# Attention projections reordered, first attention operands loaded during the projections, softmax reciprocals spread by small products

**Trace summary.** The page is one execution under the profiler, slowest core; times in us unless marked ns, Lnnn a source line. Parts: engine busy times, 40 slices in busy tenths (PEclk is TensorE's granted clock), DMA queues, the critical chain, the costliest instruction groups (busy, mean ns, idle before and its releaser), DMA issues. The chain is left out here.

```text
span 1258.0 us, 20626 instructions
## 1 busy us (share of the span) xinstructions
PE 1068.5 (85%) x6955; PEld 748.6 (60%) x6960; DVE 903.9 (72%) x1889; ACT 666.7 (53%) x1142; POOL 126.5 (10%) x107
## 2 busy tenths in 40 slices
PE   4999999499999999999999999699999957623108
PEld 4788777366666666666666666467888823311007
DVE  7345741498888988888888888546633346689998
ACT  4223310388888888888888888412311155533214
POOL 3110200000000000000000000000112045134300
PEclk9999999699999999999999999899999989855559
DMA  4677931841122222222211221454130000000003
GB/s 185 238 268 257 391 107 57 227 150 36 42 55 63 63 63 63 63 58 63 52 43 35 62 64 43 175 192 140 52 134 0 1 1 0 12 1 0 0 1 134
DMA packets 55626, 112.86 MB, mean 90 GB/s; under 512 B 7788, under 2 KB 21228, under 8 KB 55452
## 3 DMA queue, kind: packets, MB, share of 16 engines
q1 hardware_dynamic: 54988, 111.73, 28.6%
q10 hardware_dynamic: 528, 0.52, 0.1%
q0 software_dynamic: 64, 0.00, 0.0%
HBM read 83.99 MB, written 27.26 MB: 88 GB/s over the span
## 5 line engine op out<-in xcount | busy, mean ns | idle before, releaser
L655 ACT ACTIVATE b_Pr<-b_Sc,b_mins 128x1024 f32<-128x1024 f32 x256 | 295.3, 1153 | 93.1 <-PE b_psT L621 70.1
L707 DVE CUSTOM_DVE_ANT_0 b_Sc<-b_psS,b_mbias 128x1024 f32<-128x1024 f32 x256 | 312.3, 1220 | 28.0 <-PE b_psS L571 27.9
L621 PE MATMUL b_psT<-b_ident,b_Pr 128*128 128x128 f32 x2048 | 321.7, 280 | 0.6
L621 PEld LDWEIGHTS b_psT<-b_ident,b_Pr 128*128 128x128 f32 x2048 | 235.4, 141 | 140.4 <-issue 97.6
L716 DVE COPY b_PT<-b_psT 128x512 f32<-128x512 f32 x256 | 176.9, 691 | 42.7 <-PE b_psT L621 40.1
L571 PE MATMUL b_psS<-b_Ks,b_Qs 128*128 128x512 f32 x512 | 183.3, 439 | 16.4 <-DMA b_Qs<-QLd 13.6
L585 PE MATMUL b_psO<-b_PT,b_Vs 128*32 128x256 f32 x2048 | 162.1, 390 | 1.3 <-DVE b_PT L716 0.9
L663 ACT COPY b_PT<-b_psT 128x512 f32<-128x512 f32 x256 | 145.5, 569 | 13.8 <-PE b_psT L621 13.2
L571 PEld LDWEIGHTS b_psS<-b_Ks,b_Qs 128*128 128x128 f32 x512 | 78.2, 193 | 28.5 <-issue 24.4
L270 PE MATMUL a_psM<-XTh,WTh 128*128 128x512 f32 x192 | 76.0, 396 | 3.6 <-DVE WTl L345 3.6
L270 PE MATMUL a_psM<-XTl,WTh 128*128 128x512 f32 x192 | 75.5, 393 | 0.0
(11 more groups left out here) (221 smaller groups left out, 1698.1 us busy)
## 6 DMA issues: line engine op xcount, KB each, us to landing
a_xn<-in_ctx_turned SPq DMA_DIRECT2D x16, 512.0 KB, 3.4
XS<-in_ctx SPq DMA_DIRECT2D x16, 512.0 KB, 5.8
b_Qs<-QHd SPq DMA_DIRECT2D x30, 256.0 KB, 4.6
b_Qs<-QLd SPq DMA_DIRECT2D x30, 256.0 KB, 5.4
XS<-in_x SPq DMA_DIRECT2D x8, 512.0 KB, 9.1
a_wst<-in_L_xattn_w_q SPq DMA_DIRECT2D x8, 512.0 KB, 5.0
Q2d<-a_q SPq DMA_DIRECT2D x16, 256.0 KB, 4.7
QHd<-a_oh SPq DMA_DIRECT2D x16, 256.0 KB, 4.1
```

Source lines behind the costliest of these rows:

```text
L621: last_t = pe.transpose(psT[:, f, t, :], Pr[:, k % 2, kt * P:(kt + 1) * P], ident[:])
L655: act.activation(Pr[:, k % 2, :], Sc[:, k % 4, :], ACT.Exp, bias=mins[:, k % 4:k % 4 + 1], scale=-1.0, accum_out=sums[:, u, j:j + 1]).then ...
L707: dve.tensor_tensor_reduce(out=Sc[:, k % 4, :], in0=psS[:, k % 2, :], in1=mbias[:, qt, :], scale=1.0, scalar=3.4e38, op0=ALU.add, op1=ALU.min,
```

**Starting point.**

| what | number |
| --- | --- |
| median of the runs | 1259.8 us |
| the profiled execution, its time and its span | 1259.68 us, 1258.0 us |
| TensorE (PE) busy | 1068.5 us, 85% of the span |
| VectorE, ScalarE, GpSimd busy | 903.9, 666.7, 126.5 us |
| 50 to 100 us (stage A) | PE busy 50.00 us with 222 matmuls, granted clock 1.00 |
| 200 to 225, 225 to 250 us | PE busy 20.51 and 11.33 us, granted clock 1.00 and 0.59 |
| 300 to 700 us (stage B) | PE busy 399.55, VectorE 351.60, ScalarE 327.60 of 400 us |
| split of a tile into its low part on VectorE (L345) | 1.21 to 1.26 us each |
| one step of stage B without an extra product (517.70 to 519.75 us) | 2.05 us |

**Computes.**

```python
query = q @ w_q.T        # q = layernorm(x)            (2, 512, 1024), 32 heads of 32
key   = k @ w_k.T        # k = ctx_4096                (2, 1024, 256), 8 groups of 32
value = v @ w_v.T        # v = ctx_4096
scores = einsum('bghnd,bgsd->bghns', query, key) / D_HEAD ** 0.5
scores = where(mask, scores, finfo.min)
attention = softmax(scores, axis=-1)
out = einsum('bghns,bgsd->bghnd', attention, value)
x = x + out.reshape(b, n, D_MODEL) @ w_out.T
# then a linear layer with low-rank updates, a quantised product with ctx_4096,
# and a layer with 50 Sinkhorn iterations
```

**Patch.** Stage A now takes keys and values of batch 0, queries, values and keys of batch 1, in this order. The context comes laid out by feature tile, so that the first four products can be accumulated one feature tile at a time as tiles arrive; the token tiles are loaded behind it, and normalised and turned between the four products of the values. The tiles XS and XTh outlive stage A, and stage B puts its scores, probabilities, queries, keys and values into them. When the queries are done and stored, the operands of the first two pairs are loaded into XTh while batch 1's values and keys are formed; the mask is loaded earlier. The last stores of stage A are waited for in stage B. Stage B converts a quarter of the mask on VectorE and the rest on GpSimd. The probabilities have four buffers in place of two. The reciprocals are no longer turned and copied: sixteen products with a broadcast column as weights and the identity as moving operand spread them. One identity matrix serves all stages.

```diff
+class Handover:
+    def __init__(self, nc, right, stack):
+        self.XS = right.enter_context(nc.sbuf_tensor("XS", [P, NT, D], F32, side="right"))
+        self.XTh = right.enter_context(nc.sbuf_tensor("XTh", [P, KT, TOK], F32R, side="right"))
+        self.Qs = self.XTh[:, 0:4, :].rearrange("p (u a) (b q) -> p u (a b) q", u=2, q=S)
+        self.Ks = self.XTh[:, 4:6, :]
+        self.Vs = self.XTh[:, 6, 0:2 * NK * DH].bitcast(F32).rearrange("p (u k d) -> p u k d", u=2, k=NK)
+        self.mk8 = self.XS[:, NT - 1, :].bitcast(U8).rearrange("p (t k) -> p t k", t=QT)
...
+    def load_scores(self, sp, QHd, QLd, KHd, KLd, bg, u):
+        for s4, src in enumerate((QHd, QLd, QHd, QLd)):
+            sp.dma_start(self.Qs[s4 * DH:(s4 + 1) * DH, u, :, :].bitcast(F32),
+                         src[ds(bg, 1)].rearrange("a (h d) q -> d (a h) q", h=HPG)).then_inc(self.qkv_in[u], 16)
+        for s4, src in enumerate((KHd, KHd, KLd, KLd)):
+            sp.dma_start(self.Ks[s4 * DH:(s4 + 1) * DH, u, :].bitcast(F32),
+                         src[ds(bg * DH, DH), :]).then_inc(self.qkv_in[u], 16)
+    def load_values(self, sp, Vd, bg, u):
+        sp.dma_start(self.Vs[:, u, :, :].rearrange("p k d -> p (k d)"),
+                     Vd[ds(bg, 1)].rearrange("a p n -> p (a n)")).then_inc(self.qkv_in[u], 16)
...
+        NW = 2 * KVT + KT + 2 * KVT
+        K0, V0, Q0 = 0, KVT, 2 * KVT
+        V1, K1 = Q0 + KT, Q0 + KT + KVT
+        M_Q, M_V1, M_K1 = 2 * Q0, 2 * V1, 2 * K1
...
+            for c in range(2):
+                load_q2(c)
+            sp.wait_ge(turned, NT)
+            for k in range(2):
+                load_ctx1(k)
+            for t in range(KT):
+                load_w(Q0 + 2 + t)
+                if t + 2 < KT:
+                    load_ctx1(t + 2)
+                load_q2(t + 2)
+                if t == 1:
+                    store_values(0)
+                store(M_Q + 2 * t)
+                store_q2(t)
+                store(M_Q + 2 * t + 1)
...
+            sp.wait_ge(mm_done, M_V1)
             for u in range(2):
...
+                sp.wait_ge(stored[u], 32 * (KVT + KT))
+            sp.wait_ge(v_stored, 16)
             for u in range(2):
...
+                hand.load_scores(sp, QHd, QLd, KHd, KLd, u, u)
+                hand.load_values(sp, Vd, u, u)
+            load_w(NW - 2)
+            for c in range(KT, 2 * KT):
+                m = M_V1 + c - KT
+                if c + 2 < 2 * KT:
+                    load_q2(c + 2)
+                if m == M_V1 + 2:
+                    load_w(NW - 1)
+                store_q2(c)
+                if m == M_K1:
+                    store(m)
+                if m == M_K1 + 1:
+                    store_values(1)
+                    store(m)
+            for m in range(M_K1 + 2, M_K1 + 4):
+                store(m)
...
+            def turn_x(t):
+                pe.wait_ge(xn_ready, t + 1)
+                if t >= 2:
+                    pe.wait_ge(x_split, t - 1)
+                turn(xn[:, t % 2, :], t)
...
+            def first_keys():
+                LATE = KT - 3
+                pe.wait_ge(mm_free, 4)
+                for k in range(LATE):
+                    pe.wait_ge(c_split, k + 1)
+                    for w in range(KVT):
+                        pe.wait_ge(w_split, w + 1)
+                        for a, b in ((WTh, CTh), (WTh, CTl), (WTl, CTh)):
+                            for n in range(2):
+                                pe.matmul(psM[:, 2 * w + n, :], a[:, w, k, :], b[:, k, n * HALF:(n + 1) * HALF],
+                                          start=(k == 0 and a is WTh and b is CTh), stop=False)
+                for w in range(KVT):
+                    for k in range(LATE, KT):
+                        pe.wait_ge(c_split, k + 1)
+                        for a, b in ((WTh, CTh), (WTh, CTl), (WTl, CTh)):
+                            for n in range(2):
+                                mm = pe.matmul(psM[:, 2 * w + n, :], a[:, w, k, :], b[:, k, n * HALF:(n + 1) * HALF],
+                                               start=False, stop=(k == KT - 1 and a is WTl))
+                    mm.then_inc(mm_done, 2)
+            first_keys()
             pe.wait_ge(setup, 3)
-            for t in range(NT):
-                pe.wait_ge(xn_ready, t + 1)
-                turn(xn[:, t % 2, :], t - 1 if t >= 2 else None, t % 2)
-            with pe.Fori(0, KT // 2) as j:
-                for u in range(2):
-                    query_step(pe, product, j * 2 + u, u)
-            for what, i, n in order:
-                if what == "mm":
-                    ctx_tiles = NK if kv_rows(i)[0] == 0 else 2 * NK
-                    pe.wait_ge(split, max(TURN_W[i], TURN_C[ctx_tiles - 1]) + 1)
-                    m = 2 * i + n
-                    pe.wait_ge(mm_free, m + 1)
-                    mh, ml = (CTh, CTl) if kv_rows(i)[0] == 0 else (XTh, XTl)
-                    product(i % 2, mh, ml, n, m % 4)
-                elif what == "v":
-                    pe.wait_ge(mm_free, 4 + 2 * i + 2)
-                    turn(vT, n - 1, n % 2)
+            for i in range(4):
+                product(2 * V0 + i, CTh, CTl)
+                turn_x(2 * i)
+                turn_x(2 * i + 1)
+            turn_v(0)
+            for m in range(M_Q, M_V1):
+                if m == M_Q:
+                    pe.wait_ge(x_split, NT // 2)
+                elif m == M_Q + 1:
+                    turn_v(1)
+                    pe.wait_ge(x_split, NT)
+                product(m, XTh, XTl)
+            pe.wait_ge(c_split, 2 * KT)
+            for m in range(M_V1, 2 * NW):
+                product(m, CTh, CTl)
...
+            def ctx_lo(i):
+                k = i % KT
+                dve.wait_ge(c_hi, i + 1)
+                lo_part(CTl[:, k, :], CTh[:, k, :], XS[:, k, :] if i < KT else xn[:, k % 2, :], c_split)
...
+            ctx_lo(0)
+            weights_lo(0)
+            weights_lo(1)
+            for k in range(1, KT):
+                ctx_lo(k)
+            moments(0)
+            moments(1)
+            norm_scales(0)
+            weights_lo(2)
+            store_lo(0)
+            store_lo(1)
+            norm_scales(1)
+            moments(2)
+            weights_lo(3)
+            store_lo(2)
+            store_lo(3)
+            norm_scales(2)
+            moments(3)
+            moments(4)
+            norm_scales(3)
+            keep_product(2 * V0)
+            tokens_lo(0)
+            tokens_lo(1)
+            norm_scales(4)
+            moments(5)
+            keep_product(2 * V0 + 1)
+            weights_lo(4)
+            tokens_lo(2)
+            tokens_lo(3)
+            norm_scales(5)
+            moments(6)
+            moments(7)
+            norm_scales(6)
+            norm_scales(7)
+            dve.wait_ge(par, 32)
+            dve.reciprocal(qinv[:], qs[:, 0:1]).then_inc(par_ready, 1)
+            tokens_lo(4)
+            tokens_lo(5)
+            tokens_lo(6)
+            tokens_lo(7)
+            keep_values(0)
...
+        PR = 4
+        PARTS = (slice(0, NK // 2), slice(NK // 2, NK))
...
+        Sc = hand.XS[:, 0:4, :]
+        Pr = hand.XS[:, 4:4 + PR, :]
...
-            for s4, src in enumerate((KHd, KHd, KLd, KLd)):
-                sp.dma_start(Ks[s4 * DH:(s4 + 1) * DH, 0, :].bitcast(F32), src[0:DH, :]).then_inc(first_in, 16)
-            for heads, done in ((slice(0, 1), first_in), (slice(1, HPG), qkv_in[0])):
-                for s4, src in enumerate((QHd, QLd, QHd, QLd)):
-                    sp.dma_start(Qs[s4 * DH:(s4 + 1) * DH, 0, heads, :].bitcast(F32),
-                                 src[0].rearrange("(h d) q -> d h q", h=HPG)[:, heads, :]).then_inc(done, 16)
-            load_values(0, 0)
-            load_scores(1, 1)
-            load_values(1, 1)
             start_early_loads(sp)
+            for u in range(2):
+                sp.wait_ge(hand.stored[u], 32 * (KT + B * KVT))
+                sp.wait_ge(hand.q2_stored[u], 16 * NK)
+            sp.wait_ge(hand.v_stored, 16 * B)
...
-            def turn_rec(bg, u):
+            def spread_rec(bg, u):
                 pe.wait_ge(rec_ready, bg + 1)
                 pe.wait_ge(O_kept, bg + 1)
                 for qt in range(QT):
-                    last = pe.transpose(psO[0:HPG, u, qt * P:(qt + 1) * P], rec[:, u, qt * HPG:(qt + 1) * HPG],
-                                        ident[:])
-                last.then_inc(rec_turned, 1)
-            def spread_rec(bg, u):
-                pe.wait_ge(recT_ready, bg + 1)
-                pe.matmul(psO[:, u, :], headsel[:], recT[:], start=True, stop=True).then_inc(spread, 1)
+                    for h in range(HPG):
+                        one = rec[:, u, qt * HPG + h:qt * HPG + h + 1].to_broadcast([P, DH])
+                        last = pe.matmul(psO[h * DH:(h + 1) * DH, u, qt * P:(qt + 1) * P], one, ident[:],
+                                         start=True, stop=True)
+                last.then_inc(spread, 1)
...
```

(179 more changed lines are left out.)

412 lines of the change are left out of this document (157 added, 255 removed).

**Effect.** Faster: a run takes 3.0% less time than it did.

The kernel takes 1222.68 us after the change (median of four runs, 1221.92 to 1225.38), against 1260.76 us before (median of four, 1259.29 to 1262.26). The ratio is 0.9702, with a 95% interval from 0.9681 to 0.9723: 38 us, or 3.0%, less. One run of the kernel before, among the seven made beside the first four experiments, took 2693.39 us, with the chip in its slower state, and no ratio counts it.

What follows compares the result with a forecast made beforehand. The prediction took TensorE to bound the projections and the attention's steady part. Gains of 21 (projections), 3 (tail), 9.5 (attention's start), 2 (spreading) and 1 us (identity), about 36, gave 1223 us, range 1211 to 1239.

Steps and rivals of the forecast that it cites:

- TensorE bounds the projections, so an earlier start moves their end: Stage A: TensorE the bound once running; first keys can start near 9 us instead of 32.5 us.
- the 65: Stage A: the time in us near which the query products would begin.
- The last projection matmul at about 199 us, 21 us gained: End of stage A's matmuls: near 199 us instead of 219.8, 21 us gained.
- the forecast's 134: Stage A, in us: from the queries' start near 65 us to the last matmul near 199 us.
- TensorE hardly waits in the projections before the change: Stage A before the change: from 32.5 to 219.8 us TensorE hardly waits; 768 matmuls need 173 us.
- The tail of stage A, 3 us: Last matmul to stage A's close, 8.5 us before: it waits for no store, 3 us gained.
- The attention's start, 9 to 10 us: Stage B's start: operands present, fifth mask step after 8 to 9 us instead of 18.2, 9 to 10 us gained.
- The spreading, 0 to 4 us: Stage B's reciprocals: sixteen short products cost about the same as the old two-pass product and turn, 0 to 4 us gained.
- Four probability buffers give nothing: Stage B's steady part: TensorE is busy throughout, so four probability buffers give nothing.
- The way to slower, short products in line at 6.2 us a pair, about 1298 us: Stage B's spreading: products don't overlap, 6.2 us a pair instead of 1.4, adding 77 us; slower by over 0.2%: chance 0.03.

Runs made afterwards that it cites:

- the first four experiments: Kernel after with, in turn: old spreading 1235.47 us; two probability buffers 1225.59; first keys awaiting the whole context 1236.33; first operands loaded at the attention's start 1228.67.

**Why the prediction was right, and where its parts were not.**

The main cause of the measured 38 us is the earlier start of the projections: their last matmul ends 14.7 us earlier. The cheaper spreading of the reciprocals comes second with 9.8 us (7.7 in the middle of the attention, 2.1 at its end), and the readiness of the attention's operands third, 8.8 us at its start. With the first keys held back until the whole context was there, and nothing else changed, the kernel took 1236.33 us against 1222.68, 13.7 us more. Of these 10.8 us are the start: by that much the first query product came later. Another 2.3 us came from a longer wait and a low clock at the last keys. With the operands loaded at the attention's start it took 1228.67 us, 6.0 us more. With the old way of spreading the reciprocals it took 1235.47 us, 12.8 us more. (The three are not a sum over the change: the first is one part of the new start. The earlier mask, the later wait for the stores and the shared identity matrix were not tested alone.) The forecast of 1223 us met 1222.68 by luck: two of its terms were off in opposite directions, the projections 6 us too good and the spreading 8 us too poor.

- **TensorE bounds the projections, so an earlier start moves their end.** Right. The first product moved from 32.5 to 7.9 us, and when it was held back to 22.0 us the first query product came 10.8 us later and the last projection matmul 13.1 us later. VectorE's long chain between the first keys and the queries, splits, moments and token halves, did not absorb it. The queries began at 66.9 us where about 65 was forecast, but the 65 is not the sum of the prediction's own terms: a start at 9 us, 192 matmuls in 43, 8 us of transposes, 5 to 8 us of stalls and 3 us for a low clock make 68 to 71 us. The stalls and the low clock together cost less than these 8 to 11 us.
- **The last projection matmul at about 199 us, 21 us gained.** Wrong in size: it came at 205.1, 14.7 us gained. The step that failed is that 24 products of 24 matmuls follow the start of the queries with no wait and at the old rate. TensorE stood 2.65 us before the last keys, since their weights had been requested at 169.8 us behind 18 loads of attention operands and were taken up by ScalarE only at 180.2 us. With these weights requested first, the stretch from the first query product to the last projection matmul fell from 138.2 to 135.3 us; with the operand loads moved out of stage A it was 135.3 us as well. The preloading thus costs 2.9 us in the projections. The weights were taken up 10.4 us after their request. Whether they waited in the queue or shared the bandwidth with the 18 loads is open, since requesting them first removes both. The page "DMA: Bandwidth & Descriptors" of the Trainium skill, section "Issuing engines are not separate DMA queues", has the transfers of all issuing engines run on the same 16 DMA engines; here one engine requested them all, so no run tests this. The query products also ran at 0.233 us a matmul where those on the context ran at 0.227, 2.3 us over 384 matmuls. Moving the tile by 32 bytes did not change that, and its cause stays open. The queries, which began at 66.9 us and not at 65, took another 2 us. These make about 7 us where 6.1 were missing; by an estimate from the rates of 0.227 us a matmul and 0.11 us a transpose, of which 24 lie in this stretch, it needs 133.4 us without waits, 0.6 less than the forecast's 134.
- **TensorE hardly waits in the projections before the change.** This reading missed a wait. At 158.6 us TensorE had stood 3.98 us for the low parts of the context, and its granted clock was 0.50 in the 4 us behind it. Eight matmuls took 3.4 us there where at 0.227 us apiece they need 1.8. These 5.6 us went with the new order, and the wait of 2.65 us took their place, so some 3 of the 14.7 us gained are not due to the earlier start.
- **The tail of stage A, 3 us.** Right: 8.5 us became 5.9. The stage closes without waiting for its stores.
- **The attention's start, 9 to 10 us.** Right in kind and nearly in size: the fifth masked minimum comes 9.4 us after the stage's start, where 8 to 9 were forecast and it came after 18.2, so 8.8 us were gained. With the operands loaded late it came after 19.3. TensorE works at a granted clock of 0.50 from 211 to 218 us even with its operands there.
- **The spreading, 0 to 4 us.** Wrong in size: the middle of the attention became 7.7 us shorter and its end 2.1. Putting the old form back alone cost 12.8 us. The term was priced from the matmuls' own durations, 0.64 us for each pass, and taken as equal to the short products. The distance between scores would have given it: the old turn and product lengthened two steps by 0.43 and 1.22 us, 1.65 together, and the new products lengthen one by 0.88. That is 0.77 us in each of 16 pairs, 12 us. Of these 9.8 are left in the whole, since the steps without extras grew (last point).
- **Four probability buffers give nothing.** Right: with two, the attention took 539.8 us against 540.0.
- **The way to slower, short products in line at 6.2 us a pair, about 1298 us.** Did not happen: 32 passes of 276 ns each took 1.08 us together and started 0.026 us apart, where full-width transposes start 0.11 us apart. (Its 77 us on top of 1223 would be 1300 us.) "TensorE: Matmul & The Clock Gate" in the Trainium skill, section "The mechanism" of its part on packing small matmuls, has matmuls in different 32x32 tiles of the array overlap. The trace agrees: the four heads' products, each 32 columns wide, start four times as close as full-width ones.
- **A cost that was not forecast.** The step without extras grew from 2.056 to 2.071 us, since the score matmuls went from 436 to 442 ns on average. With the retained tiles 32 bytes lower they took 436 ns again and the attention 537.7 us in place of 540.0, so some 2 us of the change's gain went to the place of its tiles. Both retained tiles moved, so which of them matters is open.

**What to carry to other kernels.**

Price an operation that sits in a saturated stream by how much it lengthens the step around it, not by the duration in its own record: here 1.65 and 0.88 us, where the records suggested a draw. When loads are moved into a stretch that was free of them, look at what is requested behind them; one weight tile at the end of the queue gave back 2.65 us of TensorE. And where one engine is the bound, what a start tile by tile gains by the end of its first products is still there at the end: 10.8 us here, out of the 14.1 us by which the first product came earlier.

**What the runs showed of the hardware that was not expected.**

- The score matmuls streaming from a tile at another place in on-chip memory took 442 ns in place of 436; 32 bytes of padding brought 436 back and shortened the attention from 540.0 to 537.7 us. The four other kernels with the unpadded tile and the new spreading lay between 539.3 and 539.8 us. The query products of stage A kept their 397 ns under the same padding.
- A wait of 3.26 us in front of the last keys was followed by nine matmuls in 3.7 us at a granted clock of 0.57; a wait of 2.65 us at the same place was followed by 16 in the same time at 1.00. A wait of 3.10 us there was followed by 3.4 us at 0.52, starting 1.0 us after TensorE had gone on, and the kernel before had one of 3.98 us and 4 us at 0.50 behind it. At the kernel's start a wait of only 2.49 us, after 2.9 us of work, was followed by a granted clock of 0.72 between 14 and 20 us.
- The arrival of a 512 KB weight tile, the third transfer to be requested at the start, moved between 7.9 and 11.7 us across the traces of seven kernels that start alike, and with it, in the six that use it at once, the first query product between 64.4 and 67.5 us. That is as large as the spread between the runs of one kernel, 3.5 us in the four runs after the change.
